# Layer 0's attention stage: v kept as half-precision parts and turned during the attention's small steps, output product in three half-precision passes, constants loaded in the stage before

**Profile.** One profiled execution on the slowest core, in us unless ns is written; L12 is line 12 of the kernel. 1 busy time (PEld: TensorE's weight loads), 2 busy tenths in 40 slices (PEclk: granted clock), 3 DMA queues, 4 the chain that ended last, 5 costly groups with the idle time before them and its releaser, 6 DMA issues. The chain is left out here.

```text
span 2615.5 us, 37175 instructions
## 1 busy us (share of the span) xinstructions
PE 1977.8 (76%) x15552; PEld 1225.0 (47%) x15552; DVE 1291.3 (49%) x1222; ACT 808.9 (31%) x1207; POOL 835.6 (32%) x440
## 2 busy tenths in 40 slices
PE   2779879759999999999497866767677767775032
PEld 1576666657777777777344422223222222221022
DVE  6345445431111111111442065799999999987803
ACT  2445445430000000000142124733543443334510
POOL 1334333310000000000000030388888888883300
PEclk9889889879999999999698877888888889888565
DMA  5899999985323131310300032567677768764699
GB/s 158 254 305 313 322 300 293 307 254 159 101 70 114 57 113 57 113 57 1 102 0 10 4 105 57 130 173 193 175 189 189 191 163 201 193 160 118 200 214 291
DMA packets 192649, 419.05 MB, mean 160 GB/s; under 512 B 18092, under 2 KB 143020, under 8 KB 181868
## 3 DMA queue, kind: packets, MB, share of 16 engines
q1 hardware_dynamic: 179820, 410.51, 55.5%
q10 hardware_dynamic: 12672, 6.29, 0.9%
HBM read 293.99 MB, written 121.96 MB: 159 GB/s over the span
## 5 line engine op out<-in xcount | busy, mean ns | idle before, releaser
L676 PE MATMUL ps<-mem 128*128 128x288 f16 x5376 | 653.8, 286 | 19.2 <-DMA mem<-depthwise_out 19.2
L676 PEld LDWEIGHTS ps<-mem 128*128 128x128 f16 x5376 | 501.7, 98 | 157.3 <-DMA mem<-depthwise_out 19.5
L1658 POOL TENSOR_TENSOR mem<-mem 128x1024 f32<-128x1024 f32 x192 | 468.7, 2450 | 96.3 <-ACT mem L1592 94.0
L1567 PE MATMUL ps<-mem 128*128 128x512 f32 x768 | 429.6, 691 | 23.3 <-POOL mem L1658 19.0
L500 PE MATMUL ps<-mem 56*96 56x240 f16 (+1 forms) x5184 | 307.3, 279 | 88.3 <-DMA mem<-base_phases 59.4
L1073 POOL TENSOR_TENSOR mem<-mem 128x1536 f16<-128x1536 f32 x16 | 50.8, 3181 | 1003.1 <-ACT mem L1053 1003.1
L500 PEld LDWEIGHTS ps<-mem 56*96 56x96 f16 x5184 | 296.9, 128 | 113.6 <-DMA mem<-base_phases 62.1
L1687 DVE TENSOR_TENSOR_SCAN mem<-mem,ps 128x1024 f32<-128x1024 f32 x144 | 335.8, 2332 | 26.6 <-issue 9.0
L716 DVE TENSOR_TENSOR mem<-mem 128x384 f32<-128x384 f32 x64 | 35.7, 558 | 610.6 <-ACT mem L730 610.6
L606 DVE TENSOR_TENSOR mem<-ps,mem 96x1024 f16<-96x1024 f32 x144 | 175.4, 1220 | 219.2 <-ACT mem L545 219.2
L1567 PEld LDWEIGHTS ps<-mem 128*128 128x128 f32 x768 | 163.5, 221 | 222.0 <-issue 127.0
(11 more groups left out here) (198 smaller groups left out, 1888.2 us busy)
## 6 DMA issues: line engine op xcount, KB each, us to landing
mem<-l_bc SPq DMA_DIRECT2D x480, 256.0 KB, 4.5
depthwise_out<-mem SPq DMA_DIRECT2D x108, 512.0 KB, 9.7
mem<-depthwise_out SPq DMA_DIRECT2D x32, 1664.0 KB, 10.7
mem<-base_phases SPq DMA_DIRECT2D x72, 448.0 KB
base_phases<-mem SPq DMA_DIRECT2D x56, 512.0 KB, 9.7
mem<-in_wd SPq DMA_DIRECT2D x72, 336.0 KB
mem<-l_planes SPq DMA_DIRECT2D x48, 252.0 KB
mem<-in_x SPq DMA_DIRECT2D x4, 2048.0 KB, 11.3
```

The source lines that it names most:

```text
L676: ins = nc.tensor.matmul(ps[:, 2 * (i % 2) + h, 0:HALF], d, pw[rows, wa, k, HALF * h:HALF * h + HALF], start=(k == 0 and n == 0), stop=(k ...
L1567: ins = nc.tensor.matmul(py[:, a, :], ident, hh[:, n % 4, 512 * a:512 * a + 512], start=(n % N == 0), stop=(n % N == N - 1))
L1658: nc.gpsimd.tensor_tensor(hh[:, n % 4, :], hh[:, n % 4, :], cs[:, n % 4, :], ALU.mult).then_inc(hc_pool, 1)
```

**Old kernel.**

| what | value |
|---|---|
| time, median of 3 runs | 2612.13 us (2611.53 to 2617.65) |
| the profiled execution's own time | 2617.27 us |
| its span | 2615.5 us |
| TensorE busy (matmul / weight load) | 1977.8 us (76%) / 1225.0 us |
| VectorE, ScalarE, GpSimd busy | 1291.3, 808.9, 835.6 us |
| last ScalarE copy of `layer0_pointwise` (L735) starts | 1260.96 us |
| `attention` of layer 0, last VectorE group (L966) starts | 1292.85 us |
| last moments of layer 0 (L817) start | 1385.57 us |

**Reference program.**

```python
q = _l2norm(q)
k = _l2norm(k)
attn = jnp.einsum('bhcn,bhdn->bhcd', q, k) * temperature
...
for i, top_k in enumerate([int(C / 2), int(C * 2 / 3), int(C * 3 / 4)]):
    a = _topk_masked_softmax(attn, top_k)
    out = out + attn_scales[i] * jnp.einsum('bhcd,bhdn->bhcn', a, v)
out = out.reshape(b, c, h, w)
return _conv1x1(out, w_proj)
```

**Change tried.**

`layer0_pointwise` now keeps v as two float16 parts, the rounded value (ScalarE) and the remainder (VectorE), with the channels of both images packed in three tiles, and loads the constants of `attention` and the projection weights while its own loop runs. In `attention` of layer 0, TensorE turns the parts by a product with a float16 identity, 24 groups of 8 matmuls, of which three are issued ahead of the broadcast product; ScalarE copies each group (128x1024) out of PSUM into `vt`, nine before the exponential and fifteen after. The rank is computed in six VectorE operations on all four blocks at once instead of seventeen. The output product then goes through `product_block`: three float16 passes (high by high, low by high, high by low) over 8 column blocks with three tiles each. Layer 1's `attention` gets its one constant from a load in the stage before it.

```diff
+        vpx = mem[:, SIZE - NT * HW:SIZE].bitcast(F16).rearrange("p (a f t c) -> p a f t c", a=2, f=PHASES, t=NT)
+        early = Arena(mem, SIZE - NT * HW)
+        early.at = early.size - 1400
+        vt = mem[:, early.at - NT * HW:early.at].bitcast(F16).rearrange("p (a t n) -> p a t n", a=2, t=NT)
+        early = (early.take(HH), early.take(2), early.take(3), early.take(HD, HD), early.take(HD), early.take(2, C),
+                 early.take16(128, dt=F16))
+        layer0_pointwise(nc, sem, fresh(), ps, inp, d_dram, gacc, vpx, early, ident)
...
+    def v_parts(i):
+        f, b = i // 2, i % 2
+        return vpx[:, :, f, b], vpx[:, :, f, 2, 64 * b:64 * b + 64]
...
+                if j == NSLOT:
+                    sp.dma_start(bm[0:HC], inp["head_mask"]).then_inc(attn_consts, 16)
+                    sp.dma_start(temp[0:HC], inp["temperature_rows"]).then_inc(attn_consts, 16)
+                    sp.dma_start(scl[0:HC], inp["scales_rows"]).then_inc(attn_consts, 16)
+                    sp.dma_start(tri[0:HC], inp["tri"]).then_inc(attn_consts, 16)
+                    sp.dma_start(order[0:HC], inp["order_rows"]).then_inc(attn_consts, 16)
+                    sp.dma_start(wp[0:HC], inp["wproj0"]).then_inc(sem.wproj, 16)
...
+                    pe.wait_ge(v_lo, i - 1)
...
+                main, rest = v_parts(i)
+                v = ps[:, 2 * (i % 2) + 1, 2 * C - HALF:HALF]
+                nc.vector.tensor_tensor(main[:, 1], v[:, 0:128], main[:, 0], ALU.subtract)
+                nc.vector.tensor_tensor(rest[:, 1], v[:, 128:C], rest[:, 0], ALU.subtract).then_inc(v_lo, 1)
...
-                nc.scalar.copy(vall[:, PHASES * (i % 2) + i // 2, :], ps[:, bank + 1, 2 * C - HALF:HALF]).then_inc(qkv_out, 1)
+                main, rest = v_parts(i)
+                nc.scalar.copy(main[:, 0], ps[:, bank + 1, 2 * C - HALF:2 * C - HALF + 128])
+                nc.scalar.copy(rest[:, 0], ps[:, bank + 1, 2 * C - HALF + 128:HALF]).then_inc(qkv_out, 1)
...
+    mm = ar.take(3 * C)
...
-            pe.wait_ge(wp_loaded, 16)
-            for bh in range(BH):
-                ins = nc.tensor.matmul(ps[0:HC, bh, 0:C], attn_w[0:HC, bh, :], wp[0:HC, bh % 2, :], start=True, stop=True)
+            pe.wait_ge(sem.wproj, 16)
+            for b in range(B):
+                second = attn_w[0:HC, 2 * b + 1]
+                nc.tensor.matmul(ps[0:HC, b, 0:C], attn_w[0:HC, 2 * b, :], wp[0:HC, 0, :], start=True, stop=True)
+                nc.tensor.matmul(ps[HC:128, b, 0:C], second[:, 0:128 - HC], wp[0:HC, 1, :], start=True, stop=True)
+                ins = nc.tensor.matmul(ps[64 * b:64 * b + 64, 2, 0:C], second[:, 128 - HC:HC], wp[0:HC, 1, :], start=True, stop=True)
             ins.then_inc(m_sum, 1)
...
-            pe.wait_ge(m_out, 1)
-            for i in range(NG + 1):
-                if i < NG:
-                    b, r, q = i // 8, i // 2 % 4, i % 2
-                    if i >= 2:
-                        pe.wait_ge(v_out, i - 1)
-                    for h in range(2):
-                        for f in range(4):
-                            ins = nc.tensor.transpose(ps[0:HC, 2 * (i % 2) + h, 128 * f:128 * f + 128],
-                                                      vall[:, PHASES * b + 8 * r + 4 * q + f, HC * h:HC * h + HC], ident)
-                    ins.then_inc(v_sum, 1)
-                if i >= 1:
-                    k = i - 1
-                    b, bank = k // 8, 4 + 2 * (k % 2)
-                    pe.wait_ge(v_out, k + 1)
-                    if k >= 2:
-                        pe.wait_ge(o_add, 2 * (k - 1))
-                    for out, c0, n in ((ps[:, bank, :], 0, 128), (ps[64 * b:64 * b + 64, bank + 1, :], 128, 64)):
-                        for h in range(2):
-                            ins = nc.tensor.matmul(out, m0[0:HC, 2 * b + h, c0:c0 + n], vs[0:HC, 2 * (k % 2) + h, :],
-                                                   start=(h == 0), stop=(h == 1))
-                    ins.then_inc(o_sum, 1)
...
-                    ins = nc.scalar.copy(vs[0:HC, k, :].rearrange("p (n f) -> p f n", f=4),
-                                         ps[0:HC, k, :].rearrange("p (f n) -> p f n", f=4))
-                ins.then_inc(v_out, 1)
...
+            nc.scalar.copy(mm.rearrange("p (b c) -> p b c", b=3), ps[:, 0:3, 0:C])
+    def block_of(t, k):
+        return xt[:, t, :].rearrange("p (y r x f) -> p y r x f", y=16, r=4, x=8)[:, :, k // 2, :, 4 * (k % 2):4 * (k % 2) + 4]
+    product_block(nc, sem, ar, ps, "l0", None, mm, (0, C), 2 * C, xt, stats, x_wait=(x_loaded, 64),
+                  parts=(vt[:, 0], vt[:, 1]), scale=1.0, block_of=block_of)
...
-            sp.dma_start(bm[P_], inp["head_mask"]).then_inc(consts, 16)
-            sp.dma_start(temp[P_], inp["temperature_rows"]).then_inc(consts, 16)
-            sp.dma_start(scl[P_], inp["scales_rows"]).then_inc(consts, 16)
-            sp.dma_start(tri[P_], inp["tri"]).then_inc(consts, 16)
...
+            def turned(i):
+                f0, t = 4 * (i // NT), i % NT
+                if i >= NT:
+                    pe.wait_ge(v_out, i - NT + 1)
+                for a in range(2):
+                    for q in range(4):
+                        ins = nc.tensor.matmul(ps[:, 2 + 2 * t + a, 128 * q:128 * q + 128], vpx[:, a, f0 + q, t], ident16,
+                                               start=True, stop=True)
+                ins.then_inc(v_sum, 1)
+            for i in range(NT if layer == 0 else 0):
+                turned(i)
             pe.wait_ge(diag_k, layer + 1)
             nc.tensor.matmul(ps[P_, 0, 0:BH * HC], ones[P_, :], dg[P_].rearrange("p a c -> p (a c)"),
                              start=True, stop=True).then_inc(bcast, 1)
+            for i in range(NT, NT * PHASES // 4 if layer == 0 else NT):
+                turned(i)
         @block.scalar
         def _(act):
+            def out_of_psum(i):
+                act.wait_ge(v_sum, i + 1)
+                g, t = i // NT, i % NT
+                nc.scalar.copy(vt[:, :, t, 512 * g:512 * g + 512], ps[:, 2 + 2 * t:4 + 2 * t, :]).then_inc(v_out, 1)
             act.wait_ge(sums, layer + 1)
             nc.scalar.activation(nrm[P_], ssq[P_], ACT.Sqrt).then_inc(roots, 1)
+            for i in range(3 * NT if layer == 0 else 0):
+                out_of_psum(i)
             act.wait_ge(centred, layer + 1)
             nc.scalar.activation(e[P_], em[P_], ACT.Exp).then_inc(exped, 1)
+            for i in range(3 * NT, NT * PHASES // 4 if layer == 0 else 3 * NT):
+                out_of_psum(i)
         @block.vector
         def _(dve):
@@ -906,7 +890,7 @@
                 dve.wait_ge(chain, n[0])
             V = nc.vector
-            dve.wait_ge(consts, 64 * (layer + 1))
+            dve.wait_ge(consts, 16 * (6 if layer else 5))
...
-                for b in range(BH):
-                    ai = bc(a[P_, b, :].unsqueeze(2), [HC, HD, HD])
-                    aj = bc(a[P_, b, :].unsqueeze(1), [HC, HD, HD])
-                    cb, eb = cmp[P_, b * HD:(b + 1) * HD, :], eq[P_, b * HD:(b + 1) * HD, :]
-                    step(V.tensor_tensor(cb, aj, ai, ALU.is_gt))
-                    step(V.tensor_tensor(eb, aj, ai, ALU.is_equal))
-                    step(V.tensor_tensor(eb, eb, tri[P_], ALU.mult))
-                    step(V.tensor_tensor(cb, cb, eb, ALU.add))
-                step(V.tensor_reduce(rank[P_], cmp[P_].rearrange("p (b i) j -> p b i j", b=BH), AX, ALU.add))
+                step(V.tensor_tensor(cmp[P_], bc(a[P_].unsqueeze(2), [HC, BH, HD, HD]), bc(a[P_].unsqueeze(3), [HC, BH, HD, HD]), ALU.is_gt))
+                step(V.tensor_tensor(cmp[P_], cmp[P_], bc(tri[P_].unsqueeze(1), [HC, BH, HD, HD]), ALU.mult))
+                step(V.tensor_reduce(rank[P_], cmp[P_], AX, ALU.add))
+                step(V.tensor_reduce(fewer[P_], cmp[P_].rearrange("p b i j -> p b j i"), AX, ALU.add))
+                step(V.tensor_tensor(rank[P_], rank[P_], fewer[P_], ALU.subtract))
+                step(V.tensor_tensor(rank[P_], rank[P_], bc(order[P_].unsqueeze(1), [HC, BH, HD]), ALU.add))
...
+    def operand(xa, t, k):
+        return x16[k % 2][:, xa, t] if parts is None else parts[xa][:, t, 512 * k:512 * k + 512]
+    def block(t, k):
+        return xt[:, t, 512 * k:512 * k + 512] if block_of is None else block_of(t, k)
...
-                pe.wait_ge(x_hi, k0 + k + 1)
-                pe.wait_ge(x_lo, k0 + k + 1)
+                if parts is None:
+                    pe.wait_ge(x_hi, k0 + k + 1)
+                    pe.wait_ge(x_lo, k0 + k + 1)
                 out = [bank(0), bank(1)]
                 for t in range(2):
                     for n, (a, xa) in enumerate(PASSES):
-                        nc.tensor.matmul(out[t], w16[a][:, ia[t]:ia[t] + 128], x[:, xa, t], start=(n == 0), stop=False)
+                        nc.tensor.matmul(out[t], w16[a][:, ia[t]:ia[t] + 128], operand(xa, t, k), start=(n == 0), stop=False)
...
+                        p = ps[:, (NT * k + t) % 8, :]
```

(147 more changed lines are left out.)

**After the run.** Run time went down by 2.3%.

The changed kernel takes 2558.95 us (median of 4 runs, 2553.43 to 2562.3); the kernel before, in the same comparison, 2614.89 us (4 runs). The ratio is 0.9774, with a 95% interval of 0.975 to 0.9799, so the changed kernel is 2.3% faster by the ratio; the medians are 55.9 us apart. The profiled execution has a span of 2558.6 us, against 2615.5 us.

The account below looks back on a forecast made before the run. Layer 0's attention and output product were taken as one serial stretch, paced after the change by ScalarE's copies, then VectorE. The sum was 2612 - 56 - 4 + 1 = 2553 us, range 2542 to 2569.

Parts of the forecast that it names:

- 56 us for the attention and the product: Layer 0's attention and output product: their serial stretch, ending at about 1386.3 us before, would end near 1330.5, 56 us less.
- 4 for layer 1: Layer 1's attention: it had waited for its constants too and would gain about 4 us.
- 1 lost in the pointwise stage: Pointwise stage: splitting v adds about 1 us at the tail; in the loop TensorE's 10.5 us per block hides it.
- The constants, loaded early: Layer 0's attention: the first VectorE step waited 6.40 us on the constants and would start about 4.4 us sooner.
- The wait for the projection weights: Layer 0, ahead of the output product: the wait for these weights, until 1296.87 us, would go.
- The shorter rank: Layer 0's attention: six steps, four on 2304 elements, about 10.8 us, replace 16 steps and a reduction, 15.2 us.
- ScalarE was said to end the attention last: Layer 0's attention: 24 ScalarE copies of about 1.03 us plus 2 us end near 1289.5 us, VectorE near 1286.
- From there to the first pass: Layer 0, after the attention: small product (3.3 us), its copy and the weights' splitting; first pass starts near 1296 us.
- In the output product VectorE was said to set the pace: Layer 0's product: 8 blocks at VectorE's 4.0 us against TensorE's 3.7; 2.3 us for the first result plus 32 us.
- half clock as the risk: Turns in layer 0's attention: at half clock TensorE takes up to 1.9 us a group, the time some 14 us longer.
- the stall of 1.2 us a block: 64 pointwise blocks: low-part wait or longer copies stall TensorE, 77 us in all, giving 2630 us; chance of slower 0.02.

**Why the prediction was right, and which of its steps were not.**

The time of 2553 us, with a range of 2542 to 2569, was forecast for a measured 2558.95 us, and the gain of 59 us for a measured 55.9. The main cause is the one named: the output product of layer 0. It took 85.6 us in the kernel before and takes 34.5 us in the changed one, 51.1 of the 56.9 us by which the span shrank.

For every 512 positions of both images TensorE needed 9.18 us before (two rounds of 4.59) and needs 3.69 us now. Three things are in the difference:

- The turns of v, 1.84 us, went under the attention's small steps. Put behind these steps, where nothing covers them, they made the kernel 21.1 us slower than the changed one; that is more than the 14.7 us (eight times 1.84) which they took inside the old product, where ScalarE's copies ran beside the products.
- Both images' products went into one block, so that matmuls of half size run side by side: with that packing kept but in one float32 pass a block took 4.99 us, where the kernel before took 7.34 us for the same products, 2.35 us less.
- Three half-precision passes in place of float32 brought it from 4.99 to 3.69 us, 1.30 us less; the kernel with the float32 pass was 9.2 us slower than the changed one.

Eight times these three is 43.9 of the 51.1 us. The other 7 us lie at the start and the end of the stage, and part of them is the clock: in the trace of the kernel before, TensorE's clock was at half until 1316 us, while in a kernel with the same product and only the small steps changed it was back by 1304 us and the product took 80.2 us in place of 85.6.

The Trainium skill, in "FP8 and Floating Point Precision", section "TensorE Precision Notes", puts a true float32 product at four passes through the array. Two full products took 1.91 us in float32 and 1.40 us in three half-precision passes, a ratio of 0.73, which agrees with three passes for four.

The sum held term by term: said were 56 us for the attention and the product, 4 for layer 1 and 1 lost in the pointwise stage; measured were 54.9, 3.8 and 0.6. Inside the 54.9 us several steps were off and offset each other.

The steps one by one:

- **The constants, loaded early, were said to bring the first VectorE step 4.4 us sooner.** Measured 4.3 us in layer 0 and 3.8 us in layer 1 (4 were said). The wait for the projection weights, said to go, shrank from 2.9 to 0.5 us.
- **The shorter rank was said to cost 10.8 us in place of 15.2.** This failed. It costs 14.2 us. The step mis-sized is the reduction across rows: 5.83 us, where 2.55 us had been taken from the old reduction of the same number of elements. In a run that read the same table along its last axis it took 2.55 us; with the turns taken away from beside it, still 5.83. The elements that it adds lie 24 float32 (96 bytes) apart. The Trainium skill, in "SBUF — State Buffer", section "Door 1: The DMA port swizzle (why `[64,N]` ≈ `[32,N]`)", says that consecutive accesses within the same 16 bytes run at full bandwidth and that each step to new ones costs; by that rule a reduction across rows is slower than one along them, and the measured 5.83 against 2.55 us agrees in direction.
- **ScalarE was said to end the attention last.** This failed, for two sizes: its 128x1024 copies follow each other every 0.92 us, not 1.03 (the record of one is 1.04 us long, but the records overlap), and VectorE's reduction took 3.3 us more. VectorE ended 2.4 us after ScalarE. The two errors offset, by luck: from the start of the pointwise stage's last copy to the attention's last engine 28.5 us were said, and it took 27.8.
- **From there to the first pass 6.5 us were said; it took 8.1 us.** TensorE had 5 us without work ahead of the small product and its clock was at 0.50, 1.2 GHz, through it; a pair of records of it takes 0.93 us there. The length of the gap alone does not decide this. The gap was 2.4 us in two other runs: with the turns behind the small steps the first pair took 0.54 us, and with the last reduction read along its last axis it took 0.93 us, at the half clock again. What decides is not shown.
- **In the output product VectorE was said to set the pace, at 4.0 us a block.** This failed in the engine and a little in size. The pace is 3.69 us and TensorE's; VectorE alone, seen in the run with one pass of three, does 3.58 us. The six records of 0.67 to 0.69 us each add up to the 4.0 us that were said, but they overlap: three moments take 1.87 us. The first result came 4.2 us after the first pass, not 2.3, again because of the half clock. The sum of the two, 34.3 us said and 34.5 measured, was right by luck, because the errors cancel.
- **The clock was said to hold in the turns, with half clock as the risk.** It held in the main: the granted clock was 0.51 in the first 3.5 us of the attention and 0.92 on average through the turns. At the half clock 24 matmuls took 2.72 us, 0.91 us a group, so ScalarE's 0.92 us a copy would about have hidden them (no run held the half clock throughout). The feared 1.9 us a group was too high; eight of the old float32 turns took that at the half clock in the kernel before (1.94 us).
- **The pointwise stage was said to lose 1 us at its tail and nothing in its loop.** It lost 0.6 us in all, 0.4 of it at the tail (4.1 us from the last block's end to the last copy, where it had been 3.7); its loop took 675.3 us against 675.2. So the stall of 1.2 us a block, named as the strongest way to a slower kernel, did not come.

These windows of the changed kernel show the clock (the column behind POOL): the start of the attention, the turns, the small product, and the output product.

```profile
1264.50:1268.00 3.50, 3.11 (x25) 2.88 (x26) 1.40 (x6) 2.37 (x5) 0.00 (x0) 0.51 0.68 164
1268.00:1289.00 21.00, 14.20 (x170) 10.68 (x168) 19.60 (x26) 20.73 (x24) 0.00 (x0) 0.92 0.92 275
...
1292.70:1298.00 5.30, 5.03 (x12) 1.74 (x12) 0.00 (x0) 0.16 (x1) 0.00 (x0) 0.50 0.00 0
1298.00:1304.00 6.00, 3.63 (x12) 1.02 (x12) 0.76 (x1) 1.16 (x2) 0.00 (x0) 0.50 0.00 0
1304.00:1335.00 31.00, 28.37 (x184) 9.14 (x180) 29.43 (x48) 0.00 (x0) 0.00 (x0) 0.98 0.00 1
```

**What to carry to other kernels.**

Where a chain of small vector steps leaves TensorE and ScalarE idle, work that depends only on earlier stages goes under it almost free (here 0.2 us of cost for 23 us hidden). Before trading float32 for half-precision passes, look for half-size matmuls that can be paired across images: here the pairing was worth 2.35 us a block and the passes 1.30. And price a reduction by how its elements lie, not only by their number, and a run of equal instructions by the distance from start to start, not by the length of one record.

**What was not expected of the hardware.**

- A VectorE reduction of 96x2304 float32 to 96x96 takes 2.55 us along the rows and 5.83 us across them.
- Half-size float32 matmuls of different images run side by side: 1.01 us for a pair, 0.96 us for one full one.
- The full clock's return after TensorE starts again varied in the same unchanged work, 9 us in one kernel's trace and 19 us in the other's; in the second TensorE was busy without a gap for the last 11 us of these 19. Its fall varied too: after a gap of 2.4 us the next pair of matmul records took 0.54 us in one trace and 0.93 us in another. Why was not tried.
- The splitting of the weights, the same operation on 128x576, takes 0.76 us in layer 0 and 3.17 us in layer 1, where GpSimd subtracts beside it. Timeline of the changed kernel:

```profile
1299.46 0.76 DVE L1070 SCALAR_TENSOR_TENSOR mem<-mem 128x576 f16<-128x576 f32 x1 [7.24 <-ACT mem L1046]
...
1466.96 6.65 POOL L1064 TENSOR_TENSOR mem<-mem 128x1536 f16<-128x1536 f32 x2 [912.23 <-ACT mem L1042]
...
1467.50 3.17 DVE L1070 SCALAR_TENSOR_TENSOR mem<-mem 128x576 f16<-128x576 f32 x1 [10.18 <-ACT mem L1046]
```

In layer 2, again beside a GpSimd subtraction, the same operation on only 128x384 takes 3.13 us. That GpSimd is the cause is argued from these rows and was not tried.
